# The last part of a six-layer sandwich kernel, rebuilt: early final norms, six PSUM banks, W2 piece by piece

### Which function is being tuned?

```python
x = x + _layernorm(attn(_layernorm(x)))
x = x + _layernorm(ffn_stack(_layernorm(x)))     # the last line: final norm and add

def ffn_stack(x):                                 # six layers
    for i in range(6):
        x = attn_layer(shift_tokens(x), Wqkv[i], q_scale[i], k_scale[i], Wo[i]) + x
        x = ffn_layer(shift_tokens(x), ln_g[i], ln_b[i], W1[i], b1[i], W2[i], b2[i]) + x
    return x

def ffn_layer(x, g, bln, W1, b1, W2, b2):
    xn = (x - mu) / jnp.sqrt(var + 1e-05) * g + bln
    a, gate = jnp.split(xn @ W1 + b1, 2, -1)
    return a * gelu(gate, exact) @ W2 + b2
```

### What does the change do?

The final norms of the first three batches (12 tiles) move to a place on VectorE behind the last reciprocal and ahead of the last residual; their statistics lie in a part of the tables that is no longer read, and the normed rows replace `XB`. Their adds to `X` follow the residual. Wo of the last batch is summed in two banks, and the residual is done in two halves. The last gates and linears get a bank each and are issued alternately without waits; W2 is summed for each chunk of hidden rows in four banks, one for each tile, and stored tile by tile, each with its statistics. The last batch's scaling and its add are one operation for each tile. The load of the Gelu table is issued ahead of the last probabilities' copies. `pool` is GpSimd's program, `dve` VectorE's, `act` ScalarE's, `pe` TensorE's and `sp` that of the DMA queue.

```diff
@@ -201,6 +201,14 @@
 
         a_pnorm = stage_rows
 
+
+        EARLY = (BATCH - 1) * NT
+        spent = table[:, 0, 0:2].rearrange("p f t d -> p (f t d)")
+        e_stats_s = spent[:, 0:6 * EARLY].rearrange("p (n k) -> p n k", k=6)
+        e_mean_var = spent[:, 6 * EARLY:8 * EARLY].rearrange("p (n k) -> p n k", k=2)
+        e_var_eps = spent[:, 8 * EARLY:9 * EARLY]
+        e_rstd_s = spent[:, 9 * EARLY:10 * EARLY]
+
         X = lies_in(q_diag, 0, BATCH * NT, D)
         f_norm = xcur
         hidden = gelu
@@ -216,6 +224,9 @@
             score_ps, turn_ps, proj_ps[:, 0:512], proj_ps[:, 512:1024], ffn_ps[:, 0, :], ffn_ps[:, 1, :])
 
         a_banks = op_ps, side_ps
+        last_gate = ffn_ps[:, 1, :], proj_ps[:, 0:512], proj_ps[:, 512:1024]
+        last_out = turn_ps[:, 0, 0:P], turn_ps[:, 1, 0:P], ffn_ps[:, 1, 0:P], ffn_ps[:, 0, 0:P]
+        last_linear = ffn_ps[:, 0, :], score_ps[:, 0, :], score_ps[:, 1, :]
 
         x_in, const_in, scale_in = sem("x_in"), sem("const_in"), sem("scale_in")
         setup_pool, setup_dve = sem("setup_pool"), sem("setup_dve")
@@ -256,7 +267,7 @@
         gate_ps, gelu_out, lin_ps, hid_out, w2_ps = (sem(n) for n in ("gate_ps", "gelu_out", "lin_ps", "hid_out", "w2_ps"))
         e_stats, e_meanvar, e_eps, e_rstd, e_normed, e_added = (
             sem("e_" + n) for n in ("stats", "meanvar", "eps", "rstd", "normed", "added"))
-        stored = sem("stored")
+        stored, e_last = sem("stored"), sem("e_last")
 
         N_CONST = 8
         N_SPLIT = 2 * PARTS - 1
@@ -379,9 +390,9 @@
                 sp.dma_start(w2_s[:], w2[bass.ds(l, 1)].rearrange("o p c n -> p (o c) n")).then_inc(ffn_in, 16)
                 sp.dma_start(columns_s[:], columns[bass.ds(l, 1)].rearrange("o p n -> p (o n)")).then_inc(ffn_in, 16)
 
-            def shift_rows(f):
-
-                sp.wait_ge(xmid_out, f + 1)
+            def shift_rows(f, parts=1):
+
+                sp.wait_ge(xmid_out, f + parts)
                 whole = P - 16
                 sp.dma_start(mid[1:whole + 1, 2], mid[0:whole, 1]).then_inc(f_shift_in, 16)
                 sp.dma_start(mid[whole + 1:P, 2], mid[whole:P - 1, 1]).then_inc(f_shift_in, 16)
@@ -465,10 +476,13 @@
 
             sp.wait_ge(score_done, 2 * DEPTH * BATCH * NT)
             sp.dma_start(X, out.rearrange("b (t p) d -> p (b t) d", p=P)).then_inc(x_back, 16)
-            shift_rows(LAST)
+            shift_rows(LAST, 2)
             for b in range(BATCH):
 
-                sp.wait_ge(e_added, b + 1)
+                if b < BATCH - 1:
+                    sp.wait_ge(e_added, b + 1)
+                else:
+                    sp.wait_ge(e_last, NT)
                 sp.dma_start(out[b].rearrange("(t p) d -> p t d", p=P), X[:, NT * b:NT * b + NT, :]).then_inc(stored, 16)
             sp.wait_ge(stored, 16 * BATCH)
 
@@ -607,9 +621,12 @@
             sequence(LAST, last=True)
             divide(DEPTH * BATCH * NT - 1, 0)
             divide(DEPTH * BATCH * NT - 1, 1)
+            pool.wait_ge(e_eps, 1)
+            for b in range(BATCH - 1):
+                tiles = slice(b * NT, b * NT + NT)
+                pool.tensor_tensor(e_rstd_s[:, tiles], e_var_eps[:, tiles], minus_half[:, 0:NT], ALU.pow).then_inc(e_rstd, 1)
             inverse_root(f_eps, LAST + 1, f_rstd)
-            with pool.Fori(0, BATCH) as b:
-                inverse_root(e_eps, b + 1, e_rstd)
+            inverse_root(e_eps, 2, e_rstd)
 
         @block.vector
         def _(dve):
@@ -1030,22 +1047,62 @@
             with dve.Fori(1, LAST) as it:
                 sequence(it)
             sequence(LAST, last=True)
-            residual(LAST)
+
+            dve.wait_ge(ffn_stored, 1 + LAST)
+            dve.memset(wait_mark[:], 0.0)
+            for n in range(EARLY):
+                dve.bn_stats(e_stats_s[:, n, :], XB[:, n, :]).then_inc(e_stats, 1)
+            dve.wait_ge(e_stats, EARLY)
+            dve.memset(wait_mark[:], 0.0)
+            for n in range(EARLY):
+                dve.bn_aggr(e_mean_var[:, n, :], e_stats_s[:, n, :]).then_inc(e_meanvar, 1)
+            dve.wait_ge(e_meanvar, EARLY)
+            dve.tensor_scalar(e_var_eps, e_mean_var[:, :, 1], LN_EPS, None, ALU.add).then_inc(e_eps, 1)
+            for b in range(BATCH - 1):
+                dve.wait_ge(e_rstd, b + 1)
+                for n in range(b * NT, b * NT + NT):
+                    dve.tensor_scalar(XB[:, n, :], XB[:, n, :], e_mean_var[:, n, 0:1], e_rstd_s[:, n:n + 1], ALU.subtract, ALU.mult).then_inc(e_normed, 1)
+
+            for k in range(2):
+                dve.wait_ge(wo_ps, LAST + 1 + k)
+                dve.tensor_tensor(xmid[:, 2 * k:2 * k + 2], ffn_ps[:, k, 2 * P * k:2 * P * k + 2 * P].rearrange("p (t h d) -> p t h d", t=2, h=2),
+                                  XB[:, EARLY + 2 * k:EARLY + 2 * k + 2, :].rearrange("p t (h d) -> p t h d", h=2), ALU.add).then_inc(xmid_out, 1)
+
+            dve.wait_ge(x_back, 16)
+            for b in range(BATCH - 1):
+                dve.wait_ge(e_normed, (b + 1) * NT)
+                tiles = slice(b * NT, b * NT + NT)
+                dve.tensor_tensor(X[:, tiles, :], X[:, tiles, :], XB[:, tiles, :], ALU.add).then_inc(e_added, 1)
             ffn_stats(LAST)
             ffn_normed(LAST)
             for c in range(FC):
-                ffn_product(LAST, c)
-            ffn_store(LAST)
-
-
-            dve.wait_ge(ffn_stored, 1 + DEPTH * BATCH)
-
-            dve.wait_ge(x_back, 16)
-            with dve.Fori(0, BATCH) as b:
-                layer_norm(lambda t: tile_of(XB, b, t), lambda t: a_pnorm[:, t, :], b, e_stats, e_meanvar, e_eps, e_rstd, e_normed)
-                dve.wait_ge(e_normed, (b + 1) * NT)
-                here = X[:, bass.ds(b * NT, NT), :]
-                dve.tensor_tensor(here, here, a_pnorm[:], ALU.add).then_inc(e_added, 1)
+                dve.wait_ge(lin_ps, LAST * FC + c + 1)
+                dve.wait_ge(gelu_out, LAST * FC + c + 1)
+                dve.scalar_tensor_tensor(out=hidden[:, c, :], in0=last_linear[c], scalar=columns_s[:, 2 + 2 * c:3 + 2 * c],
+                                         in1=gelu[:, c, :], op0=ALU.add, op1=ALU.mult).then_inc(hid_out, 1)
+
+
+            for t in range(NT + 1):
+                if t < NT:
+                    dve.wait_ge(w2_ps, LAST + 1 + t)
+                    dve.tensor_tensor(XB[:, EARLY + t, :].rearrange("p (h d) -> p h d", h=2), last_out[t].rearrange("p (h d) -> p h d", h=2),
+                                      mid[:, 0:2, t, :], ALU.add).then_inc(ffn_stored, 1)
+                if t:
+                    dve.wait_ge(ffn_stored, LAST + 1 + t)
+                    dve.bn_stats(stats[:, t - 1, :], XB[:, EARLY + t - 1, :]).then_inc(e_stats, 1)
+            dve.wait_ge(e_stats, EARLY + NT)
+            dve.memset(wait_mark[:], 0.0)
+            for t in range(NT):
+                dve.bn_aggr(mean_var[:, t, :], stats[:, t, :]).then_inc(e_meanvar, 1)
+            dve.wait_ge(e_meanvar, EARLY + NT)
+            dve.tensor_scalar(var_eps[:], mean_var[:, :, 1], LN_EPS, None, ALU.add).then_inc(e_eps, 1)
+            for t in range(NT):
+                dve.tensor_scalar(a_pnorm[:, t, :], XB[:, EARLY + t, :], mean_var[:, t, 0:1], None, ALU.subtract).then_inc(e_normed, 1)
+            dve.wait_ge(e_rstd, BATCH)
+            for t in range(NT):
+                dve.wait_ge(e_normed, EARLY + t + 1)
+                dve.scalar_tensor_tensor(out=X[:, EARLY + t, :], in0=a_pnorm[:, t, :], scalar=rstd[:, t:t + 1], in1=X[:, EARLY + t, :],
+                                         op0=ALU.mult, op1=ALU.add).then_inc(e_last, 1)
 
         @block.scalar
         def _(act):
@@ -1342,14 +1399,15 @@
             with act.Fori(LAST + 2 - BATCH, LAST) as it:
                 sequence(it)
             sequence(LAST, last=True)
+            act.preload_act_table_set(GELU_SET)
             for j in range(2):
                 take_probs(DEPTH * BATCH * NT - 1, j)
             for j in range(2):
                 take_heads(DEPTH * BATCH * NT - 1, NT - 1, j)
             ffn_gain(LAST)
-            act.preload_act_table_set(GELU_SET)
             for c in range(FC):
-                ffn_gelu(LAST, c)
+                act.wait_ge(gate_ps, LAST * FC + c + 1)
+                act.activation(gelu[:, c, :], last_gate[c], ACT.Gelu, bias=columns_s[:, 3 + 2 * c:4 + 2 * c]).then_inc(gelu_out, 1)
 
         @block.tensor
         def _(pe):
@@ -1630,10 +1688,11 @@
 
                     pe.wait_ge(ffn_stored, 1 + f)
                 pe.wait_ge(o_out, (f * NT + t + 1) * 2)
+                halved = isinstance(f, int) and f == LAST
                 for m in range(PAIRS):
-                    ins = pe.matmul(ffn_ps[:, 0, t * P:(t + 1) * P], oT[:, m, t * P:(t + 1) * P], wo_s[:, m, :],
+                    ins = pe.matmul(ffn_ps[:, t // 2 if halved else 0, t * P:(t + 1) * P], oT[:, m, t * P:(t + 1) * P], wo_s[:, m, :],
                                     start=(m == 0), stop=(m == PAIRS - 1))
-                if t == NT - 1:
```

(19 more changed lines are left out.)

### Where does the old version spend its time?

One profiled execution on the slowest core, in us unless ns is written; L12 is line 12 of the kernel. 1 busy time (PEld: TensorE's weight loads), 2 busy tenths in 40 slices (PEclk: granted clock), 3 DMA queues, 4 the chain that ended last, 5 costly groups with the idle time before them and its releaser, 6 DMA issues.

```text
span 1999.8 us, 56741 instructions
## 1 busy us (share of the span) xinstructions
PE 1836.1 (92%) x21376; PEld 1412.4 (71%) x21376; DVE 1741.4 (87%) x3113; ACT 1644.0 (82%) x3063; POOL 1078.0 (54%) x653
## 2 busy tenths in 40 slices
PE   5899886799989999999999899999999998999993
PEld 3455443577778777777787688777877886788772
DVE  5777765999989999999999899999999998999963
ACT  4676665789988998899889888998899898888970
POOL 3633212566575555665555665656555666565631
PEclk7899988999999999999999999999999999999997
DMA  2000001111211111211111111112111111111110
GB/s 81 2 2 2 12 23 45 36 36 36 65 43 47 48 38 39 67 36 49 51 36 62 43 50 40 43 39 63 32 57 45 45 52 41 49 51 32 44 36 24
DMA packets 38564, 81.99 MB, mean 41 GB/s; under 512 B 6936, under 2 KB 17472, under 8 KB 38336
## 3 DMA queue, kind: packets, MB, share of 16 engines
q1 hardware_dynamic: 38336, 78.75, 13.3%
HBM read 20.08 MB, written 2.10 MB: 11 GB/s over the span
## 4 chain that ended last, share of the span: by engine, by line
PE 48%; issue 10%; DVE 10%; ACT 10%; DMA 1%; SPq 1%; DVEq 0%; ACTq 0%; POOL 0%; POOLq 0%
PE ffn_ps L1634 8%; PE score_ps L1620 7%; PE turn_ps L1603 5%; PE turn_ps L1578 5%; PE proj_ps L1563 5%; PE proj_ps L1564 4%; PE proj_ps L1565 4%; PE ffn_ps L1661 3%; PE turn_ps L1587 3%; PE ffn_ps L1667 3%; ACT q_diag L1211 2%; DVE turned L874 2%; DVE probs L899 1%; DVE ready L889 1%; ACT L1292 1%
## 5 line engine op out<-in xcount | busy, mean ns | idle before, releaser
L563 POOL TENSOR_TENSOR unit<-unit,table 128x1024 f32<-128x1024 f32 x192 | 510.0, 2676 | 416.8 <-ACT squares L1177 254.8
L568 POOL TENSOR_TENSOR probs<-probs,rrow 128x512 f32<-128x512 f32 x192 | 365.0, 1901 | 210.0 <-DVE rrow L910 209.9
L1563 PE MATMUL proj_ps<-wqkv_hi,shift_lo 128*128 128x512 f32 x576 | 305.0, 530 | 18.0 <-ACT unit L1170 11.5
L889 DVE TENSOR_TENSOR ready<-turned,rnorm 128x1024 f32<-128x1024 f32 x192 | 249.4, 1318 | 38.5 <-PE turn_ps L1578 34.0
L1578 PE MATMUL turn_ps<-ident,ready 128*128 128x128 f32 x1536 | 228.7, 277 | 48.0 <-ACT q_diag L1211 41.7
L1578 PEld LDWEIGHTS turn_ps<-ident,ready 128*128 128x128 f32 x1536 | 184.5, 143 | 105.7 <-issue 76.3
L1170 ACT ACTIVATE unit<-proj_ps 128x512 f32<-128x512 f32 x384 | 230.7, 602 | 15.2 <-PE proj_ps L1565 9.4
L1226 ACT ACTIVATE probsT<-turn_ps 64x512 f32<-64x512 f32 x384 | 227.4, 592 | 12.7 <-PE turn_ps L1587 8.1
L880 DVE TENSOR_TENSOR turned<-turned,unit 128x1024 f32<-128x1024 f32 x192 | 233.3, 1216 | 2.1 <-POOL unit L563 2.1
L839 DVE TENSOR_REDUCE ssq_pair<-squares 128x16 f32<-128x1024 f32 x192 | 231.7, 1207 | 2.6 <-ACT squares L1177 2.6
L1620 PEld LDWEIGHTS score_ps<-kT,q_diag 128*64 128x64 f32 x6144 | 195.4, 138 | 52.8 <-issue 52.8
(11 more groups left out here) (148 smaller groups left out, 3947.0 us busy)
## 6 DMA issues: line engine op xcount, KB each, us to landing
v_odd<-v_even SPq DMA_DIRECT2D x96, 384.0 KB, 3.5
v_odd<-v_even SPq DMA_DIRECT2D x72, 128.0 KB, 3.4
xcur<-XB SPq DMA_DIRECT2D x23, 256.0 KB, 3.6
gelu<-in_wqkv SPq DMA_DIRECT2D x14, 256.0 KB, 3.3
wo_s<-in_wo SPq DMA_DIRECT2D x6, 512.0 KB, 3.7
gelu<-in_wqkv SPq DMA_DIRECT2D x6, 512.0 KB, 3.8
mid<-mid SPq DMA_DIRECT2D x24, 112.0 KB, 2.1
w_s<-in_w SPq DMA_DIRECT2D x6, 384.0 KB, 3.9
```

The source lines that it names most:

```text
L563: pool.tensor_tensor(qk_rows(s, j), qk_rows(s, j), heads(row, H), ALU.mult).then_inc(own_out, 1)
L568: pool.tensor_tensor(probs[:, j], probs[:, j], each(rrow[:, j], 2 * WIN), ALU.mult).then_inc(probs_out, 1)
L889: dve.tensor_tensor(ready[:, j], turned[:, j], each(rnorm[:, s % 2, j * H:(j + 1) * H], DH), ALU.mult).then_inc(rotary_out, 1)
L1563: pe.matmul(there, shift_lo[:, tile], high, start=True, stop=False)
```

### How fast was the old version?

| what | value |
|---|---|
| time, median of 3 runs | 1999.15 us (1996.63 to 2002.39) |
| profiled execution: its own time | 2001.61 us |
| profiled execution: span | 1999.8 us |
| granted TensorE clock, mean | 0.963 |
| busy over the span: TensorE, VectorE, ScalarE, GpSimd | 92%, 87%, 82%, 54% |
| TensorE busy from 1949.00 to 1957.00 | 7.49 us |
| TensorE busy from 1979.00 to the end | 0 us |
| VectorE busy from 1979.00 to the end | 12.71 us |

### What did the forecast say?

The prediction saw no bulk-work bound where the change acts, but one serial chain after the probabilities. Savings of 13.4 + 0.3 + 1.5 + 1.1 = 16.3 us took 1999.15 to 1982.8 us, range 1980 to 1986.

### Did it help?

Run time went down by 0.84%.

The kernel took 1982.62 us (median of 6 runs, 1978.66 to 1983.58) against 1998.35 us for the kernel before (6 runs, 1996.63 to 2002.39): ratio 0.9916, 95% interval 0.9903 to 0.9929. The two medians are 15.7 us or 0.8% apart; the ratio, which isn't that of the two medians, stands for 16.8 us. The profiled execution took 1982.63 us with a span of 1980.8 us and a mean granted clock of 0.970.

What follows compares the result with a forecast made beforehand.

Steps and rivals of the forecast that it cites:

- The main step: End of the kernel on VectorE: three batches' final norms and adds leave the serial chain, saving 13.4 us.
- the smaller terms: Last sequence: 0.3 us from the residual, 1.5 from gates, linears and W2, 1.1 from the last batch's store and norm.
- The norms: Three batches' final norms on VectorE: 9.1 us with one wait left, fitting its 10.74 us idle during Wo.
- The adds: Three batches' final adds on VectorE: 2.1 us, falling into the row shift, where VectorE also idles.
- The half residual: Last residual on VectorE: with half of it already done, 0.3 us leave the chain.
- Gates, linears and W2: Last products on TensorE: six banks and an earlier W2 start save 1.5 us together.
- its first term: Last gates and linears: six banks let the products follow each other without waits, saving only 0.5 us.
- W2 starting behind the last linear: Start of W2 on TensorE: no longer 0.84 us behind the last product, saving 0.8 to 1.1 us.
- The failed step: Six banks for the last gates and linears: only 0.5 us expected, as the first four products stay slow.
- the first products stay slow: Last gates and linears: TensorE still starts at the low clock, so the first four of six products stay slow.
- The last batch's store and norm: End of W2 to last add, about 5.6 us: piecewise store and statistics, and scaling fused with the add, save about 1.1.
- The feared way: Tail: late or overrunning statistics, stores holding up the row shift and a fetch stall give 2002 us; slower by over 0.3%: 0.01.

### Why was the prediction right?

The prediction gave 1982.8 us (1980 to 1986); the kernel took 1982.62 us, 15.7 us less than before by the medians. The tail, from the start of the last whole store ahead of the changed part to the end of the span, shrank from 54.70 to 38.11 us in the traces. The main step was right and makes up most of the gain. That the figure itself is met within 0.2 us is luck: the median of the kernel before alone lay at 1998.35, 1999.24 and 2000.83 us in three groups of runs, and the smaller terms missed in both directions.

**The main cause: three batches' final norms left the serial end.** It was said that, behind the last batch's store, batch after batch takes 4.46 us, that three of them fit into VectorE's 10.74 us of idle time while TensorE works at Wo, with the adds in the wait for the row shift, and that 13.4 us go. The traces show that piece with 13.39 us before and 0 after. The kernel before with this part alone took 1982.97 us against 1999.24 us (ratio 0.9926, 0.9897 to 0.9955); the kernel after with this part left out took 1995.20 us, ratio 0.9988 to before, with an interval (0.9970 to 1.0007) that includes no difference. The norms were estimated at 9.1 us; from the end of the store that opens the tail, 1943.38, to the start of the first half of the residual, 1951.23, they took 7.85 us. The adds took 1.88 us, with 2.1 estimated.

**The half residual: as said.** 0.3 us was forecast from having half of the residual done ahead; 0.26 us was measured from the start of its last part to the statistics. The residual's last operation takes 0.42 us on half of the rows; on all of them it took 0.69 us. The first half had to wait for the norms, the second half did not.

**Gates, linears and W2: near in sum, wrong in its first term.** The forecast was 0.5 us from six banks without waits and 0.8 to 1.1 us from W2 starting behind the last linear, 1.5 in all. From the first gate to the first W2 matmul went 1.17 us, and W2 itself became 0.10 us shorter, so 1.27 us. Products start 1.71 us apart at the low clock and 0.86 us at the high one; with half of the low-clock time taken off each stretch, it is 6.48 us with two banks and W2 by tile, 5.48 us with two banks and W2 by chunk, and 5.22 us with six banks and W2 by chunk. So the banks gave 0.26 us and W2 by chunk 1.00 us. The failed step is "only 0.5 us" for the banks: it was twice what they bring. "With waits for banks in the linears" was true, but of the 0.85 us that TensorE idled in this stretch before, 0.84 us were the wait for the last product ahead of W2. That the first products stay slow was right: with seven extra matmuls in TensorE's idle time ahead of them the same stretch took 5.25 us instead of 8.33. How much of the banks' gain the low clock hides was not measured, as no run had two banks and the high clock throughout. The Trainium skill says on its page "TensorE: Matmul & The Clock Gate", section "What's actually happening", that the number of matmuls run at the low clock differs from run to run of one kernel. These traces agree: the same six products began with 6.23, 5.40 and 2.82 us at the low clock in three executions.

**The last batch's store and norm: too small.** 1.1 us was forecast to be saved by storing and taking statistics piece by piece and by scaling and adding in one operation. From the end of W2 to the last add it was 5.62 us before and 3.94 us after, 1.68 us less. Of these, 0.39 us were never in the sum: with the early norms alone moved, the piece already took 5.23 us, as the last batch was then no longer normed inside a loop over the batches. The steps named saved the other 1.29 us. Doing them whole again in the kernel after cost 1.54 us, of which 0.2 us are four single stores in place of the one of before.

**The feared way did not come.** Statistics that overrun, early output transfers that hold up the row shift, and a fetch stall of the unrolled tail would together have given 2002 us. The second half of the residual started 11.43 us behind the start of the store that opens the tail, as the whole residual did before, and from the first of the shift's transfers to the statistics it took 3.26 us in both kernels (1957.25 to 1960.51 before, 1954.58 to 1957.84 after), and the first output transfer follows the shift's three at 1956.69. No fetch stall shows either: with the 12 norms unrolled, VectorE idled in the tail only for TensorE, GpSimd and the shifted rows.

**A part that the sum left out.** The load of the Gelu table, issued earlier in the new kernel, took nothing off the chain here. In the kernel before it ran from 1965.60 to 1966.88, and ScalarE then still waited 0.86 us for the first gate.

**The sum.** The parts make 13.39 + 0.26 + 1.27 + 1.68 = 16.60 us against a forecast of 16.3: banks put too high and the last batch's norm put too low offset each other in part. The medians show 15.7 us and the ratio 16.8, with an interval (0.9903 to 0.9929) that stands for 14.2 to 19.4 us, so the small terms rest on the traces and not on the medians.

### What carries over to other kernels?

When a kernel ends in one serial chain, look for final work that belongs to data finished earlier and put it into the idle time of its own engine, where that idle time is longer than the work: here 7.85 us of norms in 10.74 us of idle time, and 1.88 us of adds in a wait for a transfer, took 13.4 us off the end. Six banks in place of two paid only 0.26 us here, where TensorE ran most of the products at its low clock; ordering the sum so that its first chunks start while the last one is still made paid 1.00 us. The low clock itself costs more than both, 3.1 us in the kernel after: the piece to look at next. To size parts of a microsecond, measure from a common event near the change, for the same code ahead of it ended up to 12.15 us apart between executions here.

### What did the runs show of the hardware?

The granted clock of one and the same instruction stream rose at different times. TensorE was idle for 6.8 to 7.0 us, then did four transposes and the six products; the clock fell in that idle time (in the kernel after it was 1.00 from 1957.00 to 1958.00 and 0.50 from 1960.85 on, with the last Wo matmul done at 1954.1) and rose 6.23, 5.40 and 2.82 us behind the first gate in three executions with six banks, and 6.03, 4.64 and 4.86 us in those with two. That alone moved the tail by up to 1.7 us, more than the banks and W2's order together (1.26 us). With seven matmuls in the idle time, the clock did not fall.

The code ahead of the change, the same in all seven traces, brought the store that opens the tail at times from 1937.24 to 1949.39 us. That goes with the clock granted early in the kernel: from 20 to 400 us it was 0.86 in the execution with the latest store (1949.39), 0.88 in the profiled one of the kernel before (1945.10), 0.89 where the store came at 1942.69 and 1942.01, and 0.90 in the three earliest (1937.24 to 1940.73). The fastest run of the kernel before, 1993.80 us, had a mean of 0.967, and the slowest, 2006.73 us, one of 0.956. Whether the clock is the whole cause isn't shown.

The chain of waits can't be followed through this tail: in the kernel after it puts a piece of 15.44 us down to "issue", in which the timeline shows the norm, the six products, W2 and the stores.

```profile
1959.40 1.01 POOL rstd L503
1960.41 15.44 issue
1975.85 1.05 POOLq L96
1976.91 0.02 issue
```
